# Fewer token splits on GpSimd, clears and first table moved ahead, next weights loaded one per pair

**Profiler page.** One profiled execution on the slowest core, in us unless ns is written; L12 is line 12 of the kernel. 1 busy time (PEld: TensorE's weight loads), 2 busy tenths in 40 slices (PEclk: granted clock), 3 DMA queues, 4 the chain that ended last, 5 costly groups with the idle time before them and its releaser, 6 DMA issues. The chain is left out here.

```text
span 1813.8 us, 59585 instructions
## 1 busy us (share of the span) xinstructions
PE 1618.4 (89%) x24668; PEld 1245.9 (69%) x24668; DVE 1530.9 (84%) x2890; ACT 1255.0 (69%) x2294; POOL 1468.0 (81%) x1496
## 2 busy tenths in 40 slices
PE   6853689999999999999999999999999999999984
PEld 2331477777777777777777777777777777777763
DVE  5986788889988889888889988889888899888844
ACT  4012477787877778778787787787777877877761
POOL 2964888888989889889888888888888988889821
PEclk9986899999999999999999999999999999999996
DMA  5000021111211111311111211111311111211110
GB/s 141 0 1 9 14 76 40 43 41 29 89 51 43 40 28 43 97 28 43 40 43 36 90 43 40 33 39 40 97 37 34 43 40 31 63 40 40 37 34 24
DMA packets 48206, 80.74 MB, mean 45 GB/s; under 512 B 13429, under 2 KB 32259, under 8 KB 47811
## 3 DMA queue, kind: packets, MB, share of 16 engines
q1 hardware_dynamic: 47938, 76.94, 14.7%
HBM read 25.80 MB, written 1.05 MB: 15 GB/s over the span
## 5 line engine op out<-in xcount | busy, mean ns | idle before, releaser
L835 POOL TENSOR_TENSOR kq<-kq,inv 128x512 f32<-128x512 f32 x384 | 393.0, 1045 | 9.0 <-DVE inv L1306 6.5
L1280 DVE TENSOR_TENSOR kq<-PS,turn_tab 128x1024 f32<-128x1024 f32 x192 | 235.0, 1224 | 138.0 <-issue 82.8
L822 POOL TENSOR_TENSOR kq<-kq,kq_sin 128x512 f32<-128x512 f32 x192 | 251.8, 1311 | 64.9 <-DVE kq_sin L1280 64.3
L828 POOL TENSOR_TENSOR sqr<-sqr 128x512 f32<-128x512 f32 x192 | 243.3, 1280 | 17.2 <-ACT sqr L1120 16.6
L823 POOL TENSOR_TENSOR kq<-kq,kq_sin 128x512 f32<-128x512 f32 x192 | 253.2, 1319 | 0.0
L917 PE MATMUL PS<-w_hi,x_hi 128*128 128x512 f32 x492 | 229.3, 466 | 17.8 <-POOL x_lo L886 15.4
L1120 ACT ACTIVATE sqr<-PS 128x512 f32<-128x512 f32 x384 | 208.2, 597 | 47.0 <-DVE kq_sin L1280 45.4
L931 PEld LDWEIGHTS PS<-ident,kq 128*128 128x128 f32 x1536 | 182.5, 141 | 83.9 <-issue 33.6
L1162 ACT ACTIVATE pT<-PS 64x512 f32<-64x512 f32 x384 | 227.0, 591 | 14.8 <-PE PS L931 10.6
L1280 DVE TENSOR_TENSOR kq_sin<-PS,turn_tab 128x1024 f32<-128x1024 f32 x192 | 233.1, 1214 | 0.0
L931 PE MATMUL PS<-ident,kq 128*128 128x128 f32 x1536 | 217.6, 275 | 16.4 <-ACT kT L1131 14.5
(11 more groups left out here) (143 smaller groups left out, 3599.6 us busy)
## 6 DMA issues: line engine op xcount, KB each, us to landing
vs<-vn SPq DMA_DIRECT2D x96, 384.0 KB, 3.7
vs<-vn SPq DMA_DIRECT2D x94, 128.0 KB, 3.5
wkq<-in_Wqkv SPq DMA_DIRECT2D x12, 512.0 KB, 5.1
rope_in<-in_rope SPq DMA_DIRECT2D x48, 128.0 KB, 3.9
w_v<-in_Wqkv SPq DMA_DIRECT2D x6, 512.0 KB, 7.7
w_o<-in_Wo SPq DMA_DIRECT2D x6, 512.0 KB, 5.6
w<-in_W SPq DMA_DIRECT2D x6, 341.0 KB, 5.3
X<-in_x SPq DMA_DIRECT2D x2, 512.0 KB, 4.8
```

Of the source, the lines that this page charges most:

```text
L822: nc.gpsimd.tensor_tensor(whole[:, :, 0:HALF], whole[:, :, 0:HALF], sines[:, :, HALF:DH], ALU.add)
L828: nc.gpsimd.tensor_tensor(part[:, :, 0:HALF], part[:, :, 0:HALF], part[:, :, HALF:DH], ALU.add).then_inc(done, 1)
L835: nc.gpsimd.tensor_tensor(part, part, by.unsqueeze(2).to_broadcast([P, 8, DH]), ALU.mult).then_inc(hat, 1)
L1280: return nc.vector.tensor_tensor(dst, src, wide(turn_tab[a.par][:, n, c, :]), ALU.mult)
```

**Timings so far.**

| | us |
|---|---|
| median of 3 runs | 1813.65 |
| lowest, highest run | 1810.01, 1814.65 |
| profiled execution: its time | 1815.6 |
| profiled execution: span of the trace | 1813.8 |
| TensorE busy (share of the span) | 1618.4 (89%) |
| VectorE busy | 1530.9 (84%) |
| GpSimd busy | 1468.0 (81%) |
| ScalarE busy | 1255.0 (69%) |

**Reference program.**

```python
x = x + layernorm(gla(layernorm(x)))
y = layernorm(x)
for i in range(6):
    t = shift_tokens(y)
    q, k, v = split(t @ Wqkv[i])                      # 128 -> 3 * 1024
    q, k = rotate(l2norm(q) * q_scale[i]), rotate(l2norm(k) * k_scale[i])
    y = softmax_over_window(q @ k.T) @ v @ Wo[i] + y
    h, gate = split(layernorm_affine(shift_tokens(y)) @ W1[i] + b1[i])
    y = h * gelu(gate) @ W2[i] + b2[i] + y
x = x + layernorm(y)
```

**Modification.** The buffers of the clears, of the rotary tables and of `one` become resident, so that phase one can fill them. In phase one, GpSimd clears them and makes the first pair's table; the first two rotary loads are issued there, too. The other engines no longer wait for the clears at the start of phase two; TensorE waits for them ahead of the first scores.

GpSimd no longer makes token halves for the first two tiles of each layer, for which TensorE waits for the tokens themselves. While no softmax is running yet (the steps of the first tiles), the halves for the next tile are made first in the step; later they stay where they were. VectorE makes the low half of new weights before the sum of squares of the same step, not behind it.

SyncE loads the next layer's K, Q and V weights behind the copies of the third, fourth and fifth pair of a layer, one 512 KB transfer each; before, all three were issued together, around the first pair of the layer.

```diff
@@ phase one, gpsimd
             nc.gpsimd.memset(XS[:, :, 0:1], 0.0).then_inc(const_ready, 1)
+            resident["clear"](nc.gpsimd)
+            pool.wait_ge(resident["rope_loaded"][0], 16)
+            resident["turn_table"](nc.gpsimd, 0, 0)
@@ phase_two_residents
+    def clear(pool):
+        for buf in kT:
+            pool.memset(buf[:, :, 0:WIN], 0.0).then_inc(init, 1)
+        for buf in xm:
+            pool.memset(buf[:, :, :], 0.0).then_inc(init, 1)
+        pool.memset(warm[:, :], 0.0).then_inc(init, 1)
+        pool.memset(one[:, :], 1.0).then_inc(init, 1)
+
+    def turn_table(pool, layer, p):
+        sc = scales[:, layer, :, :].unsqueeze(2).to_broadcast([P, 2, 2, DH])
+        pool.tensor_tensor(turn_tab[p][:, :, :, :], rope_in[p][:, :, :, :], sc, ALU.mult).then_inc(tab_ready, 1)
...
+        for pair in range(2):
+            load_rope(sp, pair, pair)
@@ phase two
+    def splits(a):
+        whole = 2
+        return a.index // (2 * POS) * (2 * POS - whole) + max(a.index % (2 * POS) + 1 - whole, 0)
+
+    def x_parts(a):
+        return 2 + 2 * a.seq if a.pair < POS // 2 else a.pair + 1
@@ sync
+            def rest_of_layer(l):
+                for n in range(2, POS):
+                    pair = l * POS + n
                     pair_of_tiles(pair, pair % 2, pair + 4 < TILES // 2)
+                    if n == 2:
+                        sp.wait_ge(w_split, (l + 1) * W_CHUNKS)
+                        sp.wait_ge(v_done, (l * 2 * POS + 2) * 2)
+                        load_wk(l + 1)
+                    if n == 3:
+                        load_wq(l + 1)
+                    if n == 4:
+                        load_wv(l + 1)
...
-                if more:
-                    sp.wait_ge(w_split, (l + 1) * W_CHUNKS)
-                    sp.wait_ge(v_done, (l * 2 * POS + 2) * 2)
-                    load_wkq(l + 1)
-                    load_wv(l + 1)
@@ gpsimd
-            pool.wait_ge(init, INIT)
...
             def step(a):
+                split = nxt.live and not whole_weights(nxt, 0)
+                if split and not t.live:
+                    round_tokens(nxt)
+                    rest_of_tokens(nxt)
...
-                if nxt.live:
...
-                    nc.gpsimd.tensor_tensor(hi[:, :], whole, one[:, :].to_broadcast([P, P]),
-                                            ALU.mult).then_inc(x_rounded, 1)
-                    pool.wait_ge(x_rounded, nxt.index + 1)
+                if split and t.live:
+                    round_tokens(nxt)
...
-                if nxt.live:
-                    nc.gpsimd.tensor_tensor(lo[:, :], whole, hi[:, :].bitcast(F32),
-                                            ALU.subtract).then_inc(x_split, 1)
+                if split and t.live:
+                    rest_of_tokens(nxt)
...
-                if a.seq == 1 and ahead.live:
+                if a.seq == 1 and ahead.live and ahead.pair > 0:
@@ tensor
-            pe.wait_ge(init, INIT)
...
-                    pe.wait_ge(x_split, a.index + 1)
+                    if whole_weights(a, 0):
+                        pe.wait_ge(x_ready, x_parts(a))
+                    else:
+                        pe.wait_ge(x_split, splits(a))
...
                     pe.wait_ge(tk_out, t.index * 2 + 2)
+                    pe.wait_ge(init, INIT)
                     put_mask(t, 0)
@@ scalar, vector
-            act.wait_ge(init, INIT)
...
-            dve.wait_ge(init, INIT)
...
+                for n, done in enumerate((k_done, q_done, v_done)):
+                    if new_weights(a.index, 2 * n) is not None:
+                        rest_of_weights(new_weights(a.index, 2 * n), range(2 * n, 2 * n + 2), done)
                 if a.live:
                     dve.wait_ge(k_halved, a.index + 1)
...
-                for n, done in enumerate((k_done, q_done, v_done)):
-                    if new_weights(a.index, 2 * n) is not None:
-                        rest_of_weights(new_weights(a.index, 2 * n), range(2 * n, 2 * n + 2), done)
```

More of the change, by code:

```diff
@@ L509, in phase_two_residents, with load_rope @@
     small_loaded = sem("small_loaded")
+    rope_in = [sb(f"rope_in{p}", [P, 2, 2, DH]) for p in range(2)]
+    turn_tab = [sb(f"turn_tab{p}", [P, 2, 2, DH]) for p in range(2)]
+    kT = [sb(f"kT{b}", [P, PAIRS, WIN + P]) for b in range(2)]
+    xm = [sb(f"xm{p}", [P, 2, P + 1]) for p in range(2)]
+    warm = sb("warm", [P, 2])
+    one = sb("one", [P, 1])
+    rope_loaded = [sem(f"rope_loaded{p}") for p in range(2)]
+    tab_ready = sem("tab_ready")
+    init = sem("init")
+    def load_rope(sp, pair, par):
+        sp.dma_start(rope_in[par][:, :, :, :].rearrange("p n c e -> p (n c e)"),
+                     env["rope"][:, pair % POS, :]).then_inc(rope_loaded[par], 16)
+    def clear(pool):
[8 more added lines that the diff above has]
+        pool.tensor_tensor(turn_tab[p][:, :, :, :], rope_in[p][:, :, :, :], sc, ALU.mult).then_inc(tab_ready, 1)
     def loads(sp):
@@ L516, in src, with load_wk, load_wq @@
             return w[l] if isinstance(l, int) else w[bass.ds(l, 1)].squeeze(0)
-        def load_wkq(l):
+        def load_wk(l):
             sp.dma_start(wkq[:, 0:INNER], src(Wqkv, l)[:, INNER:2 * INNER]).then_inc(wkq_in, 16)
+        def load_wq(l):
             sp.dma_start(wkq[:, INNER:2 * INNER], src(Wqkv, l)[:, 0:INNER]).then_inc(wkq_in, 16)
@@ L536, in load_w2 @@
                          src(W2, l)[whole * P:HIDDEN, :]).then_inc(w2_in, 16)
-        return load_wkq, load_wv, load_wo, load_w1, load_w2
+        return load_wk, load_wq, load_wv, load_wo, load_w1, load_w2
     def load_first(sp, mask_in):
@@ L588, in phase_two @@
     x_lo = [[sb(f"x_lo{p}{b}", [P, P], F32R) for b in range(2)] for p in range(2)]
-    one = sb("one", [P, 1])
     W_CHUNKS = 3 * INNER // BANK
-    rope_in = [sb(f"rope_in{p}", [P, 2, 2, DH]) for p in range(2)]
-    turn_tab = [sb(f"turn_tab{p}", [P, 2, 2, DH]) for p in range(2)]
+    rope_in, turn_tab, kT, xm, warm, one = (env["resident"][k] for k in ("rope_in", "turn_tab", "kT", "xm", "warm", "one"))
+    rope_loaded, tab_ready, init = (env["resident"][k] for k in ("rope_loaded", "tab_ready", "init"))
+    load_rope, turn_table = env["resident"]["load_rope"], env["resident"]["turn_table"]
     sqr = sb("sqr", [P, 2 * HEADS, DH])
@@ L599, in phase_two @@
     inv = [sb(f"inv{p}", [P, 2, 2, HEADS]) for p in range(2)]
-    kT = [sb(f"kT{b}", [P, PAIRS, WIN + P]) for b in range(2)]
     vn = [sb(f"vn{b}", [P, INNER]) for b in range(2)]
@@ L610, in phase_two @@
     pn = sb("pn", [P, BLOCKS, KEYS])
-    warm = sb("warm", [P, 2])
     oT = sb("o_T", [P, PAIRS, 2, P])
-    xm = [sb(f"xm{p}", [P, 2, P + 1]) for p in range(2)]
     stats = sb("stats2", [P, 2, 6])
@@ L621, in phase_two @@
     u = sb("u", [P, NCH, 2 * P])
-    init = sem("init")
     wkq_in, wv_in, wo_in, w1_in, w2_in = (env["resident"][k + "_in"] for k in ("wkq", "wv", "wo", "w1", "w2"))
@@ L626, in phase_two @@
     x_rounded, x_split = sem("x_rounded"), sem("x_split")
-    rope_loaded = [sem(f"rope_loaded{p}") for p in range(2)]
-    tab_ready = sem("tab_ready")
     k_done, q_done, v_done = sem("k_done"), sem("q_done"), sem("v_done")
@@ L720, in _ @@
         def _(sp):
[L721 to L728, removed]
+            load_wk, load_wq, load_wv, load_wo, load_w1, load_w2 = loads(sp)
             def halo(v):
@@ L747, in pair_of_tiles @@
                     sp.wait_ge(tab_ready, pair + 3)
-                    load_rope(pair + 4, par)
-            def rest_of_layer(base, last):
-                for pair in range(base + 2, base + 2 * last):
+                    load_rope(sp, pair + 4, par)
+            def rest_of_layer(l):
+                for n in range(2, POS):
+                    pair = l * POS + n
                     pair_of_tiles(pair, pair % 2, pair + 4 < TILES // 2)
-            load_rope(0, 0)
-            load_rope(1, 1)
+                    if n == 2:
[6 more added lines that the diff above has]
+                        load_wv(l + 1)
             sp.wait_ge(tab_ready, 1)
-            load_rope(2, 0)
+            load_rope(sp, 2, 0)
             sp.wait_ge(tab_ready, 2)
-            load_rope(3, 1)
+            load_rope(sp, 3, 1)
             for seq in range(2):
@@ L762, in _, with start_of_layer @@
             sp.wait_ge(tab_ready, 3)
[L763 to L767, removed]
+            load_rope(sp, 4, 0)
             pair_of_tiles(1, 1)
-            rest_of_layer(0, POS // 2)
-            def start_of_layer(l, more):
+            rest_of_layer(0)
+            def start_of_layer(l):
                 pair_of_tiles(l * POS, 0)
@@ L789, in _ @@
             for l in range(1, DEPTH - 1):
-                start_of_layer(l, True)
-                rest_of_layer(l * POS, POS // 2)
-            start_of_layer(DEPTH - 1, False)
+                start_of_layer(l)
+                rest_of_layer(l)
+            start_of_layer(DEPTH - 1)
             for pair in range((DEPTH - 1) * POS + 2, TILES // 2):
@@ L799, in _ @@
         def _(pool):
```

(11 more changed lines are left out.)

**After the run.** The edit saved 1.2% of the run time.

The changed kernel took 1791.59 us (median of 4 runs, 1789.93 to 1792.99); the kernel before took 1814.15 us beside it. The ratio is 0.9877, with a 95% interval from 0.986 to 0.9894: 22.6 us faster, where 12 had been forecast. The span of the profiled execution went from 1813.8 to 1791.2 us.

A forecast was written before the change was run, and what follows sets the result against it. The prediction took TensorE, 89% busy, to bound the body of the six layers, but not the start of phase two. It summed 4.5 + 3 + 3 + 1 = 11.5 us, rounded to 12: 1801.5 us, 8 times in 10 between 1794 and 1808.

The forecast's parts named there:

- The body gives 1 us: In the six layers after the start of phase two, shorter waits of TensorE were to save 1 us.
- The strongest way to end slower is that separate loads collide with code loading: In the layers, three 512 KB loads, five times: fifteen stalls costing 37 us, for 1839 us; chance of slower 0.04.
- The start of phase two gives 4.5 + 3 + 3 us: Start of phase two: first projection's late start 4.5 us, second tile's wait for halves 3 us, fourth tile's 3 us.
- Skipping the halves in later layers is worth 1 us at most: GpSimd's step shortens for two of sixteen tiles per layer; TensorE's 8.0 us of waits for its product shrink by 1 us.
- The clears cost nothing in phase one: Clears moved into phase one were to cost nothing, as GpSimd idled 12.85 us there.

**Why the prediction was wrong.**

The time fell by 22.6 us, from 1814.15 to 1791.59, where 12 were forecast with a range down to 1794. The main cause is the start of phase two: at the first softmax the changed kernel is 11.4 us ahead of the kernel before. What the forecast missed are two stops of TensorE for want of code, which went with the burst of loads and whose end gave 4.1 and 3.9 us. Of the rest, 0.8 us come between the first tile and the fourth, where a third such stop stood, and 1.8 us behind the last tile, where TensorE's granted clock was 0.83 in the mean instead of 0.66. These leads are read, tile by tile, from one trace of each kernel, at the start of GpSimd's softmax product.

- **"The body gives 1 us."** This step failed. It took the total of the unexplained stops ahead of the scores, 5.9 us, as too little to matter and without a link to the loads. Two of the stops, 2.48 and 2.40 us long, made up most of it; each began 7.6 to 7.8 us behind the issue of the first of four 512 KB loads. They cost 4.1 and 3.9 us, because TensorE's granted clock fell to half for some 3.4 us behind each. The cause is the code of TensorE: it comes in transfers of 16 KB, 256 instructions each; one that fell due while the weights filled the DMA engines started 14.2 us after the one before, at the end of the burst, and TensorE ran dry. Three runs show it. With the loads spread alone, no stop over 0.4 us was left among the scores, the two jumps of about 4 us in the lead came without the rest of the change, and the kernel took 1806.71 us against 1812.36. With the loads together again in the changed kernel, one stop of 3.33 us among the scores came back, at tile 34, and the time rose to 1795.16 us; at tile 66 none did, since the other parts of the change had moved the place where the code runs out, so the second jump doesn't hang on the spread loads alone. With 128 more TensorE instructions in front and the loads of before, the stops left tiles 34 and 66 and came, 2.90 and 3.13 us long, to tiles 18 and 50.
- **"The strongest way to end slower is that separate loads collide with code loading."** The mechanism was the right one, on the wrong side. The burst of before was already colliding, and no stop of over 0.5 us was left among the scores of the changed kernel with its single transfers.
- **"The start of phase two gives 4.5 + 3 + 3 us."** Right in kind, and short by about 1 us: 11.4 us at the first softmax, where the 0.5 us by which phase one ended later is already paid. The first projection starts 4.4 us earlier behind the end of phase one, as forecast. VectorE's rotation of the second tile, at 166.66 instead of 173.10, shows 2.6 us on top of the first tile's 3.9, where 3 were counted; that of the fourth, at 187.97 instead of 199.37, shows 5.0 us on top of the second's, where 3 were counted. With the clears back in phase two, 4.6 us of the lead were lost (1794.93 us); with the token halves back, 10.0 us (1800.45 us). The two overlap, because either one alone keeps the first projection behind GpSimd. VectorE's earlier weight halves, and its wait for token halves ahead of the feed-forward's sum, which the change drops as well, were in no run alone; what they give is not shown. The 0.8 us that follow up to the fourth tile fall where the third stop stood, 2.39 us long and ahead of the stretch from 250 us on that the forecast read. With the loads spread alone the lead grew by 0.9 us there; it grew by as much with them together in the changed kernel, where a stop of 1.4 us was left, so what this stop cost is open.
- **"Skipping the halves in later layers is worth 1 us at most."** Right. From tile 3 to tile 33, ahead of the first jump, the lead stayed within 1 us of 12, and with the halves back the steps of later layers were no longer.
- **"The clears cost nothing in phase one."** Right as far as it shows: GpSimd still idled 11.32 us behind them. Why phase one ended 0.5 us later is open. The 1.8 us behind the last tile came as well in the kernel before with nothing but 128 more TensorE instructions, and not (0.2 us) in the changed kernel with the clears put back, so the change isn't needed for them; what sets them is open.

**What to carry to other kernels.**

In a long unrolled program the code is a stream of transfers as well. When an engine stops inside a run of equal instructions with nothing to wait for, look at what the DMA engines carry at that time, and issue large loads one by one, with work between them. A total of a few microseconds of such stops is no bound on what they cost: compare the start of one instruction, tile by tile, to see what each of them adds. At the start of a phase, when pipelines are still empty, an engine that makes one small input for all others is worth clearing; the same work in the steady state was worth nothing here.

**What was not expected of the hardware.**

- Whether a burst of weights hurts depended on where the blocks of 256 TensorE instructions lie in the program. In the kernel before, layers 0, 2 and 4 crossed such a boundary 3.1, 4.0 and 0.9 us behind the issue of the first load and stopped for 2.4 to 2.5 us; layers 1 and 3 crossed it 4.2 and 4.8 us ahead, and layer 1 did not stop while layer 3 lost 1.0 us at most. So an edit that only adds instructions can move such a stop to another place: 128 more left the total where it was (1814.15 against 1815.04 us) with both long stops elsewhere.
- TensorE went on about 1.5 us after the missing code had landed (1.47 and 1.59 us in the kernel before, 1.53 and 1.55 with the code moved), longer than the transfer itself (1.10 us in the mean).
